# A Mamba-2 block with a ternary FFN on eight cores: clears, first weight loads, out_proj preload and x1 ring moved

### What is the reference?

```python
x = x + ssm(layernorm(x))      # x: 8 x 2048 x 2048 f32
x = x + ffn(layernorm(x))

def ssm(u):                    # Mamba-2, 64 heads of 64, 8 groups, state 128
    gate, hBC, dt = split(u @ in_proj_w, [4096, 4096 + 6144])
    hBC = silu(conv1d(hBC, conv_w, 4 taps, "SAME") + conv_b)
    hs, B, C = split(hBC, ...)
    dt = softplus(dt + dt_bias); A = -exp(A_log) * dt
    y = chunked_scan(hs * dt, A, B, C) + D * hs
    yf = y * silu(gate)
    return (norm_w * yf * rsqrt(mean(yf ** 2) + 1e-6)) @ out_proj_w

def ffn(u):                    # W_* ternary: clip(round(W / s), -1, 1) * s, s = mean|W|
    hidden = silu(u @ W_up.T) * (u @ W_gate.T)      # 8192 wide
    return hidden @ W_down.T
```

### What does the change do?

The scan's two hs*dt buffers and two state buffers are cleared at the beginning of LN1 in place of its end, and of the six convolution buffers only the five edge columns are cleared. The first three in_proj weight slabs are loaded after 11 normalised tiles in place of 8, the other seven after 14 in place of 13. The first y tile gets a place of its own, and it and the first four out_proj slabs are loaded from SyncE's queue behind the store of scan step 123, ahead of the join; the third y tile then need not wait for the first. The x1 pieces of the down projection are six in place of four.

```diff
 def dve_ln1(self, e):
+    for i in range(2):
+        e.memset(self.hsdt(i), 0.0)
+        e.memset(self.Spad(i), 0.0).then_inc(self.s_clr, 1)
     for tt in range(18):
...
 def dve_fused(self, e):
-    for i in range(2):
-        e.memset(self.hsdt(i), 0.0)
-        e.memset(self.Spad(i), 0.0).then_inc(self.s_clr, 1)
     for v in range(6):
-        e.memset(self.xc(v), 0.0).then_inc(self.s_clr, 1)
+        e.memset(self.xc(v)[:, 0:3], 0.0)
+        e.memset(self.xc(v)[:, 515:517], 0.0).then_inc(self.s_clr, 1)
     self.dve_dt(e)
...
 def pool_ln1(self, e):
     for s in range(NW):
         if s in (0, 3):
-            e.wait_ge(self.s_lnx, 8 + 5 * (s // 3))
+            e.wait_ge(self.s_lnx, 11 + s)
         self.load_w(e, s)
...
 def sp_fused(self, e):
     for q in range(128):
...
+        if q == 123:
+            self.load_first_wo(e)
+def load_first_wo(self, e):
+    e.wait_ge(self.s_dn, 320)
+    e.wait_ge(self.s_wow, 16 * 16)
+    e.wait_ge(self.s_sil, 192)
+    e.wait_ge(self.s_cv, 4 * 192)
+    e.wait_ge(self.s_yw[0], 16 * 61)
+    e.dma_start(out=self.yn_buf(0).rearrange("p (s b) -> p s b", s=32), in_=self.ynT_s[8]
+                ).then_inc(self.s_yn[0], 16)
+    self.load_wo(e, range(4))
+def load_wo(self, e, ks):
+    for k in ks:
+        e.dma_start(out=self.wo_slab(k), in_=self.wo_b[k * 128:(k + 1) * 128, :]
+                    ).then_inc(self.s_wo[k], 16)
...
 def yn_buf(self, tt):
-    return self.vb(176 + 8 * (tt % 2), 4096)
+    return self.vb(142 if tt == 0 else 176 + 8 * (tt % 2), 4096)
...
 def sp_out(self, e):
     for tt in range(16):
-        if tt >= 2:
+        if tt >= 3:
             e.wait_ge(self.s_omm, 4 * (tt - 1))
-        e.dma_start(out=self.yn_buf(tt)...)
+        if tt:
+            e.dma_start(out=self.yn_buf(tt)...)
...
 def act_out(self, e):
-    for k in range(32):
-        e.dma_start(out=self.wo_slab(k), ...)
+    self.load_wo(e, range(4, 32))
...
 def x1_piece(self, v):
-    return self.vf(196 + 2 * (v % 4), 512)
+    return self.vf(192 + 2 * (v % 6), 512)
 def load_x1(self, e, v):
-    if v >= 4:
-        e.wait_ge(self.s_ow[v % 4], 16 * (v // 4))
+    if v >= 6:
+        e.wait_ge(self.s_ow[v % 6], 16 * (v // 6))
...
 def act_ffn(self, e):
-            for v in range(4):
+            for v in range(6):
                 self.load_x1(e, v)
...
-            if v < 60:
-                self.load_x1(e, v + 4)
+            if v < 58:
+                self.load_x1(e, v + 6)
```

More of the change, by code:

```diff
@@ L262, in declare @@
         self.s_dmm2 = s("down_bank_done")
-        self.s_x1r = [s(f"x1_landed{i}") for i in range(4)]
+        self.s_x1r = [s(f"x1_landed{i}") for i in range(6)]
         self.s_dnev = s("down_evicted")
-        self.s_ow = [s(f"out_written{i}") for i in range(4)]
+        self.s_ow = [s(f"out_written{i}") for i in range(6)]
         self.s_gram = s("y_squares_done")
@@ L1104, in sp_out @@
         for tt in range(16):
-            if tt >= 2:
+            if tt >= 3:
                 e.wait_ge(self.s_omm, 4 * (tt - 1))
-            e.dma_start(out=self.yn_buf(tt).rearrange("p (s b) -> p s b", s=32),
-                        in_=self.ynT_s[(tt + 8) % 16]).then_inc(self.s_yn[tt % 2], 16)
+            if tt:
+                e.dma_start(out=self.yn_buf(tt).rearrange("p (s b) -> p s b", s=32),
+                            in_=self.ynT_s[(tt + 8) % 16]).then_inc(self.s_yn[tt % 2], 16)
             if tt >= 2:
@@ L1233, in act_out @@
     def act_out(self, e):
-        for k in range(32):
-            e.dma_start(out=self.wo_slab(k), in_=self.wo_b[k * 128:(k + 1) * 128, :]
-                        ).then_inc(self.s_wo[k], 16)
+        self.load_wo(e, range(4, 32))
         st = self.st2
@@ L1451, in dve_ffn @@
                         e.wait_ge(self.s_dmm2, v + 1)
-                        e.wait_ge(self.s_x1r[v % 4], 16 * (v // 4 + 1))
+                        e.wait_ge(self.s_x1r[v % 6], 16 * (v // 6 + 1))
                         e.scalar_tensor_tensor(self.x1_piece(v), self.pb[(j + 4) % 8],
@@ L1462, in load_x1 @@
     def load_x1(self, e, v):
-        if v >= 4:
-            e.wait_ge(self.s_ow[v % 4], 16 * (v // 4))
+        if v >= 6:
+            e.wait_ge(self.s_ow[v % 6], 16 * (v // 6))
         e.dma_start(out=self.x1_piece(v), in_=self.out_piece(self.x1_s, v)
-                    ).then_inc(self.s_x1r[v % 4], 16)
+                    ).then_inc(self.s_x1r[v % 6], 16)
     def down_buf(self, i):
@@ L1504, in act_ffn @@
                 e.dma_start(out=self.out_piece(self.out, v), in_=self.x1_piece(v)
-                            ).then_inc(self.s_ow[v % 4], 16)
-                if v < 60:
-                    self.load_x1(e, v + 4)
-        for i in range(4):
-            e.wait_ge(self.s_ow[i], 16 * 16)
+                            ).then_inc(self.s_ow[v % 6], 16)
+                if v < 58:
+                    self.load_x1(e, v + 6)
+        for i in range(6):
+            e.wait_ge(self.s_ow[i], 16 * len(range(i, 64, 6)))
 def slabs(w):
```

### What did one profiled run look like?

One profiled execution on the slowest core, in us unless ns is written; L12 is line 12 of the kernel. 1 busy time (PEld: TensorE's weight loads), 2 busy tenths in 40 slices (PEclk: granted clock), 3 DMA queues, 4 the chain that ended last, 5 costly groups with the idle time before them and its releaser, 6 DMA issues.

```text
span 4956.9 us, 66386 instructions; the slowest of 8 cores (4908.0 to 4956.9 us)
## 1 busy us (share of the span) xinstructions
PE 4644.1 (94%) x23985; PEld 2221.4 (45%) x24284; DVE 2263.1 (46%) x2700; ACT 1389.1 (28%) x1996; POOL 634.0 (13%) x684
## 2 busy tenths in 40 slices
PE   5988989989899699999999999988899999999999
PEld 3444445445445345544444444433344444444444
DVE  6666877768678522236666666544410000000000
ACT  6656666666666334421000000000000000000000
POOL 1223333223333200000000000000000000000000
PEclk8999999999999899999999999999999999999999
DMA  8677686786787699857777777777632222222333
GB/s 210 153 167 179 179 187 175 184 184 166 188 185 174 201 302 302 279 188 230 229 229 229 229 227 229 260 226 227 222 111 77 77 77 77 77 77 77 111 117 113
DMA packets 252641, 883.90 MB, mean 178 GB/s; under 512 B 35280, under 2 KB 55824, under 8 KB 219424
## 3 DMA queue, kind: packets, MB, share of 16 engines
q1 hardware_dynamic: 130368, 476.11, 34.2%
q10 hardware_dynamic: 78480, 234.43, 15.7%
q0 software_dynamic: 43472, 169.09, 11.7%
HBM read 747.14 MB, written 174.59 MB: 186 GB/s over the span
## 4 chain that ended last, share of the span: by engine, by line
PE 80%; DMA 11%; DVE 4%; issue 2%; ACT 2%; ACTq 1%; SPq 0%; POOLq 0%; DVEq 0%
PE pb L1405 35%; PE pb L609 16%; PE pb L1424 15%; PE pb L1122 8%; DMA out<-arena 2%; DMA arena<-eac_s 2%; DMA arena<-dec_s 2%; DMA arena<-wg 1%; DVE arena L737 1%; PE pb L641 1%; ACTq L1235 1%; DMA arena<-x 1%; DMA arena<-wu 1%; PE pb L663 1%; PE pb L645 1%
## 5 line engine op out<-in xcount | busy, mean ns | idle before, releaser
L1405 PE MATMUL pb<-arena 128*128 128x512 bf16 x8128 | 1754.9, 379 | 2.0 <-DVE arena L1441 2.0
L1405 PEld LDWEIGHTS pb<-arena 128*128 128x128 bf16 x8128 | 795.3, 98 | 961.0 <-issue 2.5
L609 PE MATMUL pb<-arena 128*128 128x512 bf16 x5052 | 1160.0, 381 | 14.6 <-ACT arena L930 9.5
L1424 PE MATMUL pb<-arena 128*128 128x512 bf16 x4014 | 899.0, 384 | 52.1 <-DVE arena L1453 29.7
L609 PEld LDWEIGHTS pb<-arena 128*128 128x128 bf16 x5120 | 498.5, 98 | 586.1 <-issue 26.3
L1492 ACT ACTIVATE arena<-pb,c_scal 128x1024 bf16<-128x1024 f32 x128 | 142.4, 1113 | 2113.1 <-PE pb L1405 1571.3
L1441 DVE TENSOR_TENSOR arena<-arena,pb 128x1024 bf16<-128x1024 bf16 x128 | 156.2, 1221 | 1124.8 <-PE pb L1405 1108.1
L1424 PEld LDWEIGHTS pb<-arena 128*128 128x128 bf16 x4096 | 403.4, 99 | 547.7 <-issue 77.3
L737 DVE SCALAR_TENSOR_TENSOR arena<-arena,c_convw 128x512 f32<-128x512 bf16 (+2 forms) x576 | 504.8, 876 | 74.3 <-ACT arena L908 33.9
L1122 PE MATMUL pb<-arena 128*128 128x512 bf16 x1992 | 472.3, 380 | 29.5 <-DMA arena<-wo_b 18.8
L1337 DVE SCALAR_TENSOR_TENSOR arena<-arena,c_scal 128x2048 bf16<-128x2048 f32 x192 | 451.5, 2352 | 20.8 <-DVE arena L1334 0.9
(11 more groups left out here) (126 smaller groups left out, 3027.9 us busy)
## 6 DMA issues: line engine op xcount, KB each, us to landing
tern_s<-arena POOLq DMA_DIRECT2D x192, 512.0 KB, 8.2
arena<-tern_s SPq DMA_DIRECT2D x192, 512.0 KB, 4.0
arena<-wd ACTq DMA_DIRECT2D x128, 512.0 KB, 8.7
arena<-wu SPq DMA_DIRECT2D x64, 1024.0 KB, 5.8
arena<-wg SPq DMA_DIRECT2D x64, 1024.0 KB, 8.3
arena<-wd SPq DMA_DIRECT2D x64, 1024.0 KB, 7.6
arena<-wps POOLq DMA_DIRECT2D x80, 512.0 KB, 14.3
arena<-wu SPq DMA_DIRECT2D x65, 512.0 KB, 5.6
```

What stands on the lines that cost most here:

```text
L609: mm = e.matmul(self.pb[n % 3], w[:, k * 128:(k + 1) * 128], self.xlnT()[:, k, tb * 512:(tb + 1) * 512], start=(k == 0), stop=(k == 15))
L1405: mm = e.matmul(self.pb[b + 2 * part + blk], self.ring(t)[:, k * 128:(k + 1) * 128], self.xT()[:, 4 * blk:4 * blk + 4, k, :], start=(k == ...
L1424: mm = e.matmul(self.pb[tt], self.h(8 * g8 + es)[:, tt * 128:(tt + 1) * 128], self.ring(2 * m + es // 4)[:, (es % 4) * 512:(es % 4 + 1) * ...
```

### How fast was the old version?

| | before |
|---|---|
| median of 3 runs | 4960.58 us |
| the profiled execution's own time | 4958.47 us |
| span of the slowest core (of 4908.0 to 4956.9) | 4956.9 us |
| busy, TensorE / VectorE / ScalarE / GpSimd | 94% / 46% / 28% / 13% |
| chain that ended last: TensorE / DMA / VectorE / issue | 80% / 11% / 4% / 2% |
| DMA, mean over the span | 178 GB/s |
| DMA, slices of 124 us around the joint (1735 to 1983 us) | 302, 302 GB/s |
| DMA in the first half of the FFN / in the second half's FFN up part | about 227 / 77 GB/s |

### Did it help?

Change in run time: -0.82%.

The changed kernel takes 4920.45 and 4921.48 us, against a median of 4959.74 us before. The ratio is 0.9918 (95% interval 0.9897 to 0.9939), about 41 us less; by the medians it is 39 us.

What follows compares the result with a forecast made beforehand. Transfers and VectorE were taken to bound the kernel through LN1 and at the joint, TensorE elsewhere. The terms 32 + 6 + 2 + 4 = 44 us took 4960.6 to 4917 us, expected between 4903 and 4936.

Steps and rivals of the forecast that it cites:

- Down projection, forecast 32 us: First half's down projection: with six x1 pieces the last load goes out 10.7 us earlier at each of three block changes.
- forecast 6 us for moving the clears: Between LN1 and the dt table: clears held VectorE 7.4 us; tiny clears of 1.5 us stay, 6 us gained.
- 2 for the later weight slabs: At the start: later in_proj slabs relieve the last x tiles, an estimated 2 us gained.
- The joint, forecast 4 us net: Between scan and out_proj, bound by traffic: 6 us leave, the preload may cost 2 us, net 4 us gained.
- took 6 us off it for the loads moved ahead: At the joint: 3 MB move ahead but the third y tile enters, so 2 MB, 6 us, leave.
- charged 2 us for these in the scan's tail: In the scan's tail: the preload shares the queue of the last decay rows and may cost 2 us.

### Why was the prediction right, and where two of its terms were not?

**The main cause.** The kernel is about 41 us faster mainly because the x1 ring of the down projection (the buffers into which pieces of x1 are loaded, to be added to a bank and stored) is deeper. With six pieces in place of four and nothing else changed, the lowest time was 4926.82 us against 4958.53 (ratio 0.9947, interval 0.9922 to 0.9971). The stretch from the first to the last matmul of the down projection fell from 1833.6 to 1803 us, and the time behind the last matmul from 10.3 to 4.1 us. ScalarE's queue runs store, wait for the landing, load, one after the other, and VectorE must have the piece before it can free TensorE's bank. TensorE's waits for these evictions fell from 29.7 us in 12 waits to 2.5 us in 2.

**Down projection, forecast 32 us: right in mechanism and size.** It was said that the last load would move up by two rounds of the queue, and the two quantised tiles and TensorE's restart with it, at three block changes. The mean over the cores is 30.5 us less. The first change, from the first eviction to TensorE's restart, fell from 37.4 to 27.0 us. Five pieces alone gave 32.1 us there and 16.3 us less in all, which rules out that any spare piece is enough, or that the quantising alone sets the stall. The wait of 5.4 us for the second quantised tile stayed, as the forecast order implies: TensorE's waits for quantised tiles were 18.0 us before and 20.3 us after.

**The end of the kernel, not in the sum: 6 us missed.** The prediction looked for the ring's stalls in TensorE's waits, and behind the last matmul there is no TensorE to wait. The chain before shows it: four stores of 3.2 to 3.7 us one after the other, a load of 3.0 us and only then the last eviction, at 4953.64 us. After, that stretch is 4.3 us as a mean and not 10.3. The Trainium skill, "DMA: Bandwidth & Descriptors", section "Anatomy of one DMA — SWDGE (gpsimd) path", gives a DMA issued from GpSimd a fixed cost of about 2 us, most of it the receipt of the last write, heaviest for HBM. The stores here go out from ScalarE's queue, and their times leave room for a cost of that size: 3.2 us for 256 KB at the end. In the first half, with the tile loads and stores beside them, the same stores took 3.2 to 10.5 us.

**The start, forecast 6 us for moving the clears and 2 for the later weight slabs: the 6 were right, the 2 are not shown.** The way from LN1 to the dt table went from 11.5 to 6.0 us. LN1 itself ended 0.9 us earlier in the kernel after and 1.6 us earlier with clears and slabs alone (84.7 to 83.8 and 83.1 us), while it ended at 84.5 to 86.7 us in the five kernels with the start untouched. The table thus starts 6.4 to 7.1 us earlier. That this gain lasts to the end was taken for granted; no run shows it, since the scan behind it was 10 to 11 us longer in both kernels with the new start.

**The joint, forecast 4 us net: wrong, it is nothing.** The joint is the way from the scan's last step to the sum of |W| in out_proj. The forecast took 6 us off it for the loads moved ahead, and charged 2 us for these in the scan's tail. The step that failed is that price: it measured 6.4 to 6.5 us. The 6 us taken from the joint were right (68.0 to 61.9 us). The preload's 3 MB went ahead of a gate weight tile that VectorE sums inside the scan step, and VectorE stood for 5.8 us (6.8 us with the preload alone). The prediction had named only the last decay rows as what shares the queue. One load of these did stand in the chain of the kernel after, with 10.0 us, but it landed at 1690.8 us, inside the 1.2 us that VectorE from 1689.9 us on spent on the gate tile. Besides, ScalarE waited 5.3 us in place of 2.1 for a tile of out_proj weights that came through its own queue. So the moved traffic also cost where the order in SyncE's queue plays no part. The Trainium skill, "DMA: Bandwidth & Descriptors", section "Queues, rings and completion order", says that on each DMA engine a queue's descriptors are consumed in ring order. The late landing of the gate tile and the decay rows agrees with this, but no run separates the order from the traffic. With the same loads issued behind the scan's last store the tail was back at 38.7 us. The joint then took 69.5 us, so tail and joint together were 108.2 us, against 106.6 with no preload at all; there the loads went out only 3.3 us ahead of the others. Neither placing gained anything. That the joint as a whole is bound by its traffic fits this, and was not isolated further.

**The scan's body, not forecast.** It was 10 us longer as a mean of the cores in the kernel after (1516.5 against 1506.2 us), but five kernels with the start untouched spread from 1506 to 1528 us. It stays open whether the later slabs or the shifted start have a part in it. The sum of the forecast was 44 us and 41 was measured. That the two are so near is partly luck: 6 us missed at the end stand against 4 us too many at the joint, and the scatter of the scan is larger than either. As means of the eight cores the spans of the two profiles differ by 33.0 us only, with the 10 us of the scan in them.

### What carries over to other kernels?

A ring that is refilled in a queue of store, wait, load costs one round for every piece that a burst needs beyond the ring's depth. Count the burst (here 8) against the depth, find the rounds in the chain, and look also behind the last matmul, where no wait of TensorE shows them. A prefetch moved ahead of a stage boundary is paid for by the small loads that stand behind it in the same queue: list them all, also those of side jobs that an engine in the critical loop waits for. Loads of other queues in the same stretch can pay for it too.

### What did the runs show of the hardware?

A store of 256 KB landed in 3.2 us at the end of the kernel. In the chains of the three block changes of the first half, the first store took 7.3 to 8.4 us with four pieces and 9.2 to 10.5 us with five or six, and the others took 3.2 to 6.2 us. So the first round of a burst was the dearest.

In the first block change TensorE's granted clock fell to its lower level (0.50 of full speed, 1.2 GHz) behind its waits for banks. Before the change, 8 matmuls behind a wait of 3.55 us took 3.57 us:

```profile
3239.07 3.57 PE L1424 MATMUL pb<-arena 128*128 128x512 bf16 x8 [3.55 <-DVE arena L1453]
```

The 8 matmuls behind the only such wait shown above for the kernel after (1.19 us) took 1.89 us, which is full speed, and there the clock fell only behind the last wait of 5.42 us. Over the whole block change the granted clock was 0.84 before (3219.50 to 3257.00 us) and 0.96 after (3224.50 to 3252.00 us). These slow matmuls are not what the change saved, since in both kernels TensorE waited 5.42 us at the end of the stretch for VectorE anyway.

Windows of core 6 before and core 7 after (us, busy of each engine, granted clock, DMA share, GB/s):

```profile
3219.50:3257.00 37.50, 24.22 (x93) 9.46 (x94) 12.80 (x13) 0.00 (x0) 1.31 (x2) 0.84 0.54 159
```

```profile
3224.50:3252.00 27.50, 20.90 (x97) 9.13 (x95) 12.73 (x13) 0.00 (x0) 1.36 (x3) 0.96 0.62 190
```
